# A pre-norm transformer layer on one core: repeated chunks and units written out in full, against the same bodies in hardware loops

## The chip, the cores and the metric

The kernel runs on 1 core of one Trainium2 chip. The metric is the device time of one execution in microseconds (us). Lower is better. The kernel before takes 2270.29 us, the median of 3 runs (2268.86 to 2285.2).

## What is computed

One layer, all in fp32: attention on the normalised input, added to the input, then a feed-forward block on the normalised sum, added again. 4 sequences of 2048 tokens, 256 features, 16 heads of 16.

```python
x = x + attn(layernorm(x))          # x: (4, 2048, 256)
x = x + ffn(layernorm(x))

def attn(x):
    q, k, v = split(x @ W_attn + b_attn, 3)        # 16 heads of 16
    scores = q @ k.T * 0.25                        # causal, 2048 x 2048 per head
    return softmax(scores) @ v @ W_proj + b_proj
def ffn(x):                                        # hidden width 1024
    h = bitlinear(x, w_fc) + gate * (x @ v.T @ fast_b.T @ u.T)
    r = maximum(h, 0)
    return bitlinear(r * r, w_proj)
def bitlinear(x, w):                               # weights rounded to -1, 0, 1
    scale = clip(mean(abs(w), axis=1), 1e-5)
    return x @ (clip(round(w / scale), -1, 1) * scale).T
```

## The kernel before

The program is written engine by engine: for each of the five engines a function issues its instructions in order, and the engines meet only at semaphores (`wait_ge(sem, value)`, `then_inc(sem, 1)`). Nothing schedules the work; the order in the code is the order on each engine. There are four stages, one after another, with a barrier between them:

- `build_prep` (L177): weights.
- `build_qkv` (L437): for each of 16 chunks of 512 tokens (4 sequences x 4 chunks), norm, transposes, q, k and v; q, k and v go to scratch in HBM. DVE norms, ACT and DVE split values into a high and a low part, PE multiplies.
- `build_attention` (L602): 16 units, each one sequence and four heads (`UNITS` = BATCH * GROUPS). A unit is 36 steps (`STEPS`, L65: 3, 7, 11 and 15 for its four chunks of queries). In a step PE forms scores of up to four heads, one bank of `ps_s` each (`BANKS` = 3 banks in a ring), ACT takes the exponential of each bank (L848) and frees it, and PE multiplies the probabilities of two steps ago with v (`values`, L980, `PV_BEHIND` = 2). Between these, `order(s, last)` (L112) places the maxima of a unit that comes 40 items later: PE forms scores of query rows in `ps_m` (L926), DVE reduces them (L871). POOL masks the diagonal (L786). SP loads q, k and v of the next unit and stores results.
- `build_mlp` (L1021): for each of 16 chunks, output projection, norm, hidden layer in eight parts (ACT relu L1178 and square L1183, DVE square L1144, POOL low part L1119), second product (PE, L1241).

Every engine walks the chunks through `over_chunks(eng, body)` (L144) and the units through `over_units(eng, body)` (L647). Both are Python loops over numbers, so each body is written out 16 times, and every semaphore value in a wait and every address is a constant of the instruction. The bodies also take a number that is held in a register: `uses` (L652), `zero` (L139), `early` (L660) and `await_` (L765) ask whether `n` is a Python integer. Buffers alternate by parity (`u`), so that two bodies in a row use fixed addresses in SBUF. Only DRAM addresses depend on `n` itself.

A wait value is a count since the start, for example the number of banks that ACT has taken:

```python
def taken(n, k):                                   # L668
    return OPENED_ROWS + USES * n + k + 1
act.wait_ge(ring_filled, taken(n, k))              # L847
act.activation(probs[:, s % RING, x], ps_s[:, k % BANKS], ACT.Exp).then_inc(ring_taken, 1)
```

An instruction of an engine can hold one wait itself. Where it needs two, the other becomes an instruction of its own ahead of it, which only waits (EVENT_SEMAPHORE in the trace); the function `wait_apart` (L364) makes such a one on purpose.

Of the kernel before, what the change touches and what calls it, by code (L numbers as in the profile page):

```python
# [45 lines left out]
UNITS = BATCH * GROUPS  # L46
# [97 lines left out]
def over_chunks(eng, body):  # L144

    total = BATCH * NCH
    for n in range(total):
        body(n, n // 2, n % 2, total - 1 - n)  # L150


# [284 lines left out]
def build_qkv(nc, io, keep, scr):  # L437

    with ExitStack() as ctx:
# [25 lines left out]
        @block.sync  # L465
        def _(sp):
            load(sp, 0, 0)
            load(sp, 1, 1)

            def body(n, used, u, left):  # L470
                for m in range(4):

                    sp.wait_ge(l_done, 4 * n + m + 1)
                    dst = (scr["q"] if m < KD else scr["k"]).rearrange("b a (f d) (c s) -> b f c d a s", f=KD, s=CH)
                    dst = dst[bass.ts(n // NCH, 1), m % KD, bass.ts(n % NCH, 1)].rearrange("o i d a s -> (o i d) a s")
                    sp.dma_start(dst, parts[u][:, m].bitcast(F32)).then_inc(parts_stored[u], 16)
                sp.wait_ge(v_copied, 2 * n + 2)
                dst = scr["v"].rearrange("b p (c t) g e -> b c p (t g e)", c=NCH)[bass.ts(n // NCH, 1), bass.ts(n % NCH, 1)]
                sp.dma_start(dst.rearrange("o i p e -> (o i p) e"), v_out[u][:].rearrange("p t h e -> p (t h e)")
                             ).then_inc(v_stored[u], 16)  # L480

            over_chunks(sp, body)
            for i in range(2):
                sp.wait_ge(parts_stored[i], 16 * 4 * uses)
                sp.wait_ge(v_stored[i], 16 * uses)
# [9 lines left out]
        def _(dve):  # L495
# [12 lines left out]
            def body(n, used, u, left):  # L508
# [12 lines left out]
                for i in range(2):  # L521
# [6 lines left out]
                    last.then_inc(v_copied, 1)  # L528

            over_chunks(dve, body)  # L530

        @block.scalar
        def _(act):
            norm.take_root(act, 0)
            copy_high(act, xn_t[0], ps_t, xt_ready, xt_copied, 0)
            norm.take_root(act, 1)

            def body(n, used, u, left):
                if left >= 2:


                    act.wait_ge(xn_ready, n + 1)
                    load(act, n + 2, u)
                if left >= 1:

                    copy_high(act, xn_t[1 - u], ps_t, xt_ready, xt_copied, KD * (n + 1))
                if left >= 2:
                    norm.take_root(act, n + 2)
                for m in range(4):
                    act.wait_ge(qk_ready, 4 * n + m + 1)  # L550
                    if m == 0 and not zero(used):

                        act.wait_ge(parts_stored[u], 16 * 4 * used)
                    act.activation(parts[u][:, m, 0], ps_qk[:, m], ACT.Identity, bias=keep["b_qk"][:, m:m + 1]
                                   ).then_inc(qk_copied, 1)

            over_chunks(act, body)
# [44 lines left out]
def build_attention(nc, io, keep, scr):  # L602

    with ExitStack() as ctx:
# [41 lines left out]

        def over_units(eng, body):  # L647

            for n in range(UNITS):
                body(n, n % 2, n == 0, n == UNITS - 1)  # L650

        def uses(n, u, by):  # L652

# [28 lines left out]
        def _(sp):  # L682
# [47 lines left out]
            def body(n, u, first, last):  # L730
# [20 lines left out]
                if last:  # L751
                    store_acc(n, NCH - 1)
                    store_recip(n, NCH - 1)

            over_units(sp, body)
            for i in range(2):
                sp.wait_ge(acc_stored[i], 16 * NCH * UNITS // 2)
# [3 lines left out]
        def _(pool):  # L761
# [31 lines left out]
            def body(n, u, first, last):  # L793
                for s in range(NS):
# [4 lines left out]
                    if s in DIAGONALS:  # L799
                        mask(n, s, last)  # L800

            over_units(pool, body)

        @block.scalar
        def _(act):
# [33 lines left out]
            def body(n, u, first, last):  # L839
# [16 lines left out]
                if last:  # L856
                    copy_acc(n, NCH - 1)

            over_units(act, body)

        @block.vector
# [445 lines left out]
```

## Time and profile before

| | |
|---|---|
| median of 3 runs | 2270.29 us |
| the profiled execution, its time | 2270.29 us |
| its span, first to last instruction | 2268.5 us |
| instructions in the trace | 40453 |
| mean granted TensorE clock | 0.953 |
| PE matmul busy | 2073.5 us (91%) |
| DVE busy | 1843.8 us (81%) |
| ACT busy | 1445.2 us (64%) |
| POOL busy | 470.6 us (21%) |

The span lies 1.8 us below the time of the same execution, which is also the median. Busy time is the time in which an engine had an instruction at work; register, branch and semaphore instructions do not count as busy. PE's matmuls overlap each other and their ends are modelled, so its share is not a share of its peak.

### The profile page before, as it was taken

To read this page: it belongs to the slowest core of one execution; us is meant where nothing else is said; L and a number is where in the kernel's file an instruction comes from. 1 tells how busy PE (TensorE), PEld (TensorE's weight loads), DVE (VectorE), ACT (ScalarE), POOL (GpSimd) and SP (SyncE) were. 2 spreads that over 40 slices of the span, in tenths; PEclk is the share of its full clock that TensorE was granted. 3 is DMA by queue.
4 is the path that set the end of the run, shared out by engine and by line. 5 is a ranking of instruction groups with operands and counts; after the bars stand their busy time and mean duration, and the time that the engine had idled before them with its cause. 6 is when DMAs were issued, how large, how long until landed. Compare 5 with 4: busy or idle time off the path is not lost. (4 is left out here: it accounts for less than half of the span.)

```text
span 2268.5 us, 40453 instructions
## 1 busy us (share of the span) xinstructions
PE 2073.5 (91%) x15605; PEld 1217.2 (54%) x15605; DVE 1843.8 (81%) x2413; ACT 1445.2 (64%) x2768; POOL 470.6 (21%) x621
## 2 busy tenths in 40 slices
PE   3996799999999999999999999999999488888888
PEld 2885344444444444444444444444443277777777
DVE  7995878888888888888888888888882288888776
ACT  1332078887877878777788788787788244444444
POOL 0000011111110111101111011110110256666664
PEclk8998589999999999998999999999999699999999
DMA  2998321221223112121121212222210212222220
GB/s 90 338 374 317 61 46 54 68 64 55 59 60 74 46 51 70 56 68 46 51 72 54 68 51 53 69 62 57 54 53 11 89 43 70 75 75 75 75 75 28
DMA packets 162976, 184.69 MB, mean 81 GB/s; under 512 B 41936, under 2 KB 102880, under 8 KB 160736
## 3 DMA queue, kind: packets, MB, share of 16 engines
q1 hardware_dynamic: 154112, 174.50, 26.2%
q10 hardware_dynamic: 8672, 7.60, 1.0%
q8 instruction: 123, 2.02, 0.4%
q14 instruction: 69, 0.57, 0.1%
HBM read 104.16 MB, written 76.02 MB: 79 GB/s over the span
## 5 line engine op out<-in xcount | busy, mean ns | idle before, releaser
L848 ACT ACTIVATE probs<-ps_s 128x512 f32<-128x512 f32 x2176 | 1148.6, 602 | 295.6 <-PE ps_s L961 281.8
L871 DVE TENSOR_REDUCE maxes<-ps_m 128x2 f32<-128x1024 f32 (+1 forms) x960 | 1134.2, 1217 | 175.7 <-PE ps_m L926 119.3
L961 PE MATMUL ps_s<-qs,ks 50*128 50x512 f32 (+3 forms) x2560 | 805.4, 413 | 9.8 <-ACT probs L848 9.8
L926 PE MATMUL ps_m<-ks,qs 48*128 48x512 f32 (+3 forms) x2560 | 723.3, 429 | 37.8 <-DMA ks<-ones 24.8
L961 PEld LDWEIGHTS ps_s<-qs,ks 50*128 50x128 f32 x2560 | 403.8, 188 | 490.1 <-ACT probs L848 455.0
L980 PE MATMUL ps_acc<-probs,vs 128*32 128x512 f32 (+3 forms) x5120 | 594.3, 546 | 11.9 <-ACT acc_sb L831 10.9
L926 PEld LDWEIGHTS ps_m<-ks,qs 48*128 48x128 f32 x2560 | 364.4, 191 | 140.6 <-DVE maxes L871 61.6
L786 POOL TENSOR_SCALAR_AFFINE_SELECT probs<-probs 128x512 f32<-128x512 f32 x256 | 158.3, 637 | 759.3 <-ACT probs L848 759.3
L1119 POOL TENSOR_TENSOR hid<-square,hid 128x512 fp32r<-128x512 f32 x128 | 196.1, 1552 | 186.3 <-DVE square L1144 177.3
L932 PE MATMUL ps_m<-mask_half,ident_half 64*128 64x128 bf16 x2048 | 211.2, 227 | 0.0
L980 PEld LDWEIGHTS ps_acc<-probs,vs 128*32 128x32 f32 x5120 | 108.9, 108 | 171.6 <-issue 108.2
L874 DVE TENSOR_REDUCE maxes<-ps_m 128x2 f32<-128x768 f32 (+1 forms) x256 | 161.7, 685 | 35.7 <-PE ps_m L932 35.7
L1144 DVE TENSOR_TENSOR square<-relu 128x512 f32<-128x512 f32 x128 | 135.0, 1074 | 59.2 <-ACT relu L1178 50.3
L1241 PE MATMUL ps_y<-w,hid 128*128 128x256 f32 x1024 | 142.4, 301 | 1.5 <-POOL hid L1119 1.4
L1241 PEld LDWEIGHTS ps_y<-w,hid 128*128 128x128 f32 x1024 | 137.4, 208 | 2.2 <-POOL hid L1119 2.1
L774 POOL CAST max_parts<-neg_max 128x16 fp32r<-128x16 f32 x64 | 12.7, 198 | 603.3 <-DVE neg_max L880 603.3
L1178 ACT ACTIVATE relu<-ps_h 128x512 f32<-128x512 f32 x128 | 76.3, 596 | 68.8 <-PE ps_h L158 60.0
L156 PE MATMUL ps_h<-mxn_t,w 128*128 128x512 f32 x256 | 105.7, 413 | 2.6 <-DVE mxn_t L434 1.4
L932 PEld LDWEIGHTS ps_m<-mask_half,ident_half 64*128 64x128 bf16 x2048 | 96.4, 98 | 14.2 <-issue 3.0
L157 PE MATMUL ps_h<-mxn_t,w 128*128 128x512 f32 x256 | 103.5, 404 | 0.0
L158 PE MATMUL ps_h<-mxn_t,w 128*128 128x512 f32 x256 | 102.1, 399 | 0.0
L1183 ACT ACTIVATE hid<-relu 128x512 fp32r<-128x512 f32 x128 | 81.0, 633 | 4.1
(126 smaller groups left out, 1589.7 us busy)
## 6 DMA issues: line engine op xcount, KB each, us to landing
qs<-q_scr SPq DMA_DIRECT2D x384, 64.0 KB, 2.7
ks<-k_scr SPq DMA_DIRECT2D x384, 64.0 KB, 2.8
q_scr<-parts SPq DMA_DIRECT2D x32, 512.0 KB, 4.3
k_scr<-parts SPq DMA_DIRECT2D x32, 512.0 KB, 5.7
v_scr<-v_out SPq DMA_DIRECT2D x16, 1024.0 KB, 7.5
vs<-v_scr SPq DMA_DIRECT2D x16, 1024.0 KB, 6.1
o_scr<-acc_sb SPq DMA_DIRECT2D x64, 256.0 KB, 2.9
o_in<-o_scr SPq DMA_DIRECT2D x32, 256.0 KB
```

The source lines that it names most:

```text
L156: pe.matmul(out, sh, mh, start=start, stop=False)
L786: pool.affine_select(out=tile, in_=tile, compare_op=ALU.is_ge, fill=0.0, base=0, pattern=[[0, GH], [1, P]], channel_multiplier=-1).then_in ...
L848: act.activation(probs[:, s % RING, x], ps_s[:, k % BANKS], ACT.Exp).then_inc(ring_taken, 1)
L871: last = dve.tensor_reduce(maxes[c % 2][:, :, pairs, tt, i], banks, AX.X, ALU.max)
L874: last = dve.tensor_reduce(maxes[c % 2][:, :, p, tt, i], ps_m[:, 2 * slot:2 * slot + 2, col:col + width], AX.X, ALU.max)
L926: last = pe.matmul(ps_m[:, 2 * slot + r, col:col + width], qs[par][rows, c, p, tt * P:(tt + 1) * P], ks[par][rows, i, p, 0:width], start=T ...
L932: last = pe.matmul(ps_m[:, 2 * slot + r, col + width - P:col + width], ident_half[rows, half], mask_half[rows, half], start=False, stop=(h ...
L961: last = pe.matmul(ps_s[:, k % BANKS, at:at + width], ks[u][rows, j // TT, p, j % TT * P:(j % TT + 1) * P], qs[u][rows, c, p, q0:q0 + widt ...
L980: last = pe.matmul(ps_acc[h * VW:(h + 1) * VW, q0:q0 + width], vs[u][:, j, h], probs[:, s % RING, h % banks_of(s), at:at + width], start=( ...
L1119: pool.tensor_tensor(hid[:, 1, m], square[:, m], hid[:, 0, m].bitcast(F32), ALU.subtract).then_inc(low_done, 1)
L1144: dve.tensor_tensor(square[:, m], relu[:, m], relu[:, m], ALU.mult).then_inc(square_done, 1)
L1241: last = pe.matmul(ps_y[:, i, (tt % 2) * DIM:(tt % 2 + 1) * DIM], hid[:, a, m, tt * P:(tt + 1) * P], keep["w2"][:, m], start=(m == 0 and a ...
```

## The change

Both walkers are written as hardware loops over pairs of bodies. `over_chunks` writes chunks 0, 1, 14 and 15 out and runs chunks 2 to 13 in a loop of 6 turns; `over_units` writes units 0 and 15 out and runs units 1 to 14 in a loop of 7 turns. Inside a loop `i` is a register, so `n` = 2i + u is an expression of it, and so is each wait value and each DRAM address that depends on `n`. Nothing else is changed; line numbers after L152 move up by 5, and after L655 by 8.

```diff
     total = BATCH * NCH
-    for n in range(total):
+    for n in (0, 1):
+        body(n, 0, n, total)
+    with eng.Fori(1, total // 2 - 1) as i:
+        for u in range(2):
+            body(2 * i + u, i, u, total)
+    for n in (total - 2, total - 1):
         body(n, n // 2, n % 2, total - 1 - n)
@@
         def over_units(eng, body):
 
-            for n in range(UNITS):
-                body(n, n % 2, n == 0, n == UNITS - 1)
+            body(0, 0, True, False)
+            with eng.Fori(0, (UNITS - 2) // 2) as i:
+                body(2 * i + 1, 1, False, False)
+                body(2 * i + 2, 0, False, False)
+            body(UNITS - 1, 1, False, True)
```

The compute instructions of each engine keep their order. What is new stands between them. On PE, at the start of unit 1 in the attention stage, before (`ps_s` are the scores, `ps_m` the scores for the maxima; the semaphores in brackets are what a row and a pure wait ahead of it wait for):

```order
L926 MATMUL ps_m<-ks,qs 128x512 [waits stack_in0_3,slot_freed]
L926 MATMUL ps_m<-ks,qs 128x512
L961 MATMUL ps_s<-qs,ks 128x512 [waits rows_in0,ring_taken]
L961 MATMUL ps_s<-qs,ks 128x512 [waits ring_taken]
L926 MATMUL ps_m<-ks,qs 128x512 [waits slot_freed]
L926 MATMUL ps_m<-ks,qs 128x512
```

and the same place now, at the head of the loop:

```order
L934 MATMUL ps_m<-ks,qs 128x512
L655 UNCONDITIONAL_BRANCH
L655 ISA
L963 ISA [waits ring_taken]
L969 MATMUL ps_s<-qs,ks 128x512 [waits rows_in0]
L955 REGISTER_ALU
L969 MATMUL ps_s<-qs,ks 128x512 [waits ring_taken]
L927 ISA
L934 MATMUL ps_m<-ks,qs 128x512 [waits slot_freed]
L934 MATMUL ps_m<-ks,qs 128x512
```

Each new wait value is made by a REGISTER_ALU (one addition or multiplication) or an ISA row (several at once) ahead of the instruction that uses it. At the first matmul of the unit the wait for the bank (`ring_taken`) has moved from the matmul onto a register instruction, and the wait for the row data (`rows_in0`) onto the matmul. The loop ends with:

```order
L934 MATMUL ps_m<-ks,qs 128x512 [waits stack_in1_3,slot_freed]
L934 MATMUL ps_m<-ks,qs 128x512
L655 REGISTER_ALU
L655 COMPARE_AND_BRANCH
L969 MATMUL ps_s<-qs,ks 128x512 [waits rows_in0,ring_taken]
```

On ACT, some steps into a unit, before (`probs` is the ring of probabilities, `acc_sb` the copied sums of a finished chunk):

```order
L848 ACTIVATE probs<-ps_s 128x512 [waits ring_filled,pv_done]
L848 ACTIVATE probs<-ps_s 128x512 [waits ring_filled] x3
L831 COPY acc_sb<-ps_acc 128x512 [waits sums_in0,acc_stored0,pv_done]
L848 ACTIVATE probs<-ps_s 128x512 [waits ring_filled,pv_done]
L848 ACTIVATE probs<-ps_s 128x512 [waits ring_filled] x3
```

and in the loop, the copy and the exponentials around it:

```order
L856 ACTIVATE probs<-ps_s 128x512 [waits ring_filled]
L835 ISA
L837 ISA [waits pv_done]
L838 REGISTER_ALU [waits acc_stored1]
L839 COPY acc_sb<-ps_acc 128x512 [waits sums_in1]
L852 REGISTER_ALU
L855 REGISTER_ALU [waits pv_done]
L856 ACTIVATE probs<-ps_s 128x512 [waits ring_filled]
L855 REGISTER_ALU
L856 ACTIVATE probs<-ps_s 128x512 [waits ring_filled]
```

Every exponential has its own addition ahead of it and keeps its wait for `ring_filled`. In the last stage, ACT at the start of a chunk (`mxn_t` is the turned norm, `relu` and `hid` parts of the hidden layer), before:

```order
L417 ACTIVATE root_mlp<-var_mlp 128x4 [waits norm_chain_mlp]
L427 CAST mxn_t<-mps_t 128x512 [waits turned] x2
L1178 ACTIVATE relu<-ps_h 128x512 [waits square_done,hid_ready]
L1183 ACTIVATE hid<-relu 128x512 [waits y_ready,relu_done]
L1178 ACTIVATE relu<-ps_h 128x512 [waits square_done,hid_ready]
```

and at the head of the loop, in the first of its two bodies:

```order
L151 UNCONDITIONAL_BRANCH
L151 ISA
L432 CAST mxn_t<-mps_t 128x512 [waits turned]
L431 REGISTER_ALU
L432 CAST mxn_t<-mps_t 128x512 [waits turned]
L1182 ISA
L1185 ISA [waits hid_ready]
L1186 ACTIVATE relu<-ps_h 128x512 [waits square_done]
L1191 ACTIVATE hid<-relu 128x512 [waits y_ready,relu_done]
L1182 REGISTER_ALU
L1185 REGISTER_ALU [waits hid_ready]
L1186 ACTIVATE relu<-ps_h 128x512 [waits square_done]
```

Here the wait for the product (`hid_ready`) has moved from the relu onto a register instruction ahead of it. In the second body of the loop it stays on the relu.

## Rows read from the trace of the kernel before

**Rows 1.** The page: span, busy time by engine, and one group of weight loads.

```profile
span 2268.5 us, 40453 instructions
...
PE 2073.5 (91%) x15605; PEld 1217.2 (54%) x15605; DVE 1843.8 (81%) x2413; ACT 1445.2 (64%) x2768; POOL 470.6 (21%) x621
...
L961 PEld LDWEIGHTS ps_s<-qs,ks 50*128 50x128 f32 x2560 | 403.8, 188 | 490.1 <-ACT probs L848 455.0
```

**Rows 2.** Windows by stage: prep, qkv, attention, feed-forward (columns as named).

```profile
core 0: us, PE busy (x) PEld busy (x) DVE busy (x) ACT busy (x) POOL busy (x), PEclk, DMA share, GB/s
0.00:36.40 36.40, 16.36 (x53) 9.53 (x53) 28.93 (x45) 6.99 (x14) 1.64 (x11) 1.00 0.31 96
36.40:279.00 242.60, 189.63 (x1084) 151.19 (x1086) 192.91 (x493) 61.97 (x116) 4.53 (x7) 0.82 0.77 261
279.00:1777.00 1498.00, 1467.54 (x12170) 707.65 (x12168) 1256.29 (x1300) 1183.54 (x2302) 183.70 (x380) 0.99 0.21 56
1777.00:2268.50 491.50, 400.01 (x2304) 348.86 (x2304) 365.66 (x576) 192.75 (x337) 280.76 (x224) 0.91 0.24 69
```

**Rows 3.** Timeline of the last unit: one step (start, length, engine, line, operation).

```profile
1754.13 0.29 PEld L961 LDWEIGHTS ps_s<-qs,ks 50*128 50x128 f32 x3 [0.84 <-ACT probs L848]
...
1754.67 2.07 ACT L848 ACTIVATE probs<-ps_s 128x512 f32<-128x512 f32 x4 [0.53 <-PE ps_s L961]
1755.32 0.18 PEld L961 LDWEIGHTS ps_s<-qs,ks 50*128 50x128 f32 x1 [0.89 <-ACT probs L848]
...
1755.74 1.07 PE L980 MATMUL ps_acc<-probs,vs 128*32 128x512 f32 x8
1756.73 0.29 PEld L961 LDWEIGHTS ps_s<-qs,ks 50*128 50x128 f32 x3 [0.84 <-ACT probs L848]
```

**Rows 4.** Longest waits of the whole execution (us in total, times, longest).

```profile
PEld ps_s L961 <- ACT probs L848: 455.0, 769, 1.7
ACT probs L848 <- PE ps_s L961: 281.8, 529, 17.3
...
ACT relu L1178 <- PE ps_h L158: 60.0, 18, 4.2
...
DVE square L1144 <- ACT relu L1178: 50.3, 59, 3.6
...
PEld ps_m L926 <- issue: 43.6, 49, 1.7
```

**Rows 5.** The chain that ended last, in a stretch of the feed-forward stage.

```profile
1958.23 0.02 issue
1958.25 0.61 ACT relu L1178
1958.86 0.02 issue
1958.88 1.30 DVE square L1144
1960.18 0.02 issue
1960.20 0.02 POOLq L1118
1960.22 0.09 issue
1960.31 0.71 POOL hid L1119
```

**Rows 6.** The page: the two queues that carry instructions, and two small loads.

```profile
q8 instruction: 123, 2.02, 0.4%
q14 instruction: 69, 0.57, 0.1%
...
ks<-k_scr SPq DMA_DIRECT2D x384, 64.0 KB, 2.8
...
sums<-acc_sb SPq DMA_DIRECT2D x256, 2.0 KB, 1.7
```

**Rows 7.** Windows around the first unit, for the granted clock.

```profile
282.00:306.00 24.00, 24.00 (x112) 11.79 (x114) 15.29 (x15) 14.20 (x29) 2.88 (x6) 0.51 0.16 39
306.00:330.00 24.00, 23.87 (x226) 12.30 (x219) 21.90 (x24) 19.12 (x38) 2.87 (x6) 1.00 0.30 58
```

## The prediction

> **What bounds the kernel now.** I read the page first: PE is busy for 91% of the span, DVE 81%, ACT 64% [rows 1]. Then the windows by stage: of 2268.5 us, prep takes 36.4, the q/k/v stage 242.6, attention about 1498 and the feed-forward stage 491.5 [rows 2]. Attention decides. Its timeline shows what a step is made of. Even in the last unit, where no maxima are left to compute, a step takes 2.60 us, from one load of score weights at 1754.13 to the next at 1756.73 [rows 3]. The reader is to see a ring of two engines there: PE loads score weights at 1754.13; ACT starts four exponentials 0.54 us later, at 1754.67; 0.65 later the first has freed a bank and PE loads again (1755.32); 0.42 later the products with v begin (1755.74); after 0.99 of them the next scores come (1756.73). 0.54 + 0.65 + 0.42 + 0.99 = 2.60. ACT works 2.07 of the 2.60 and idles 0.53. The list of waits says the same over the whole run: PE's score weights wait 455.0 us for the exponentials, ACT 281.8 us for scores [rows 4]. So attention is bound by how fast a semaphore passes between PE and ACT plus the work on that ring, and anything added on the ring counts 36 times a unit. The feed-forward stage is a chain through all engines: relu, square, low part, each 0.02 us after the last, but 0.02 + 0.09 = 0.11 us where an instruction that only waits (POOLq) stands between [rows 5]. That 0.11 is the one price in this trace for a wait that the engine's queue does not hold itself.
>
> **The change, part by part.** It removes no computation and no wait, and keeps the order of the compute instructions. It adds register instructions, moves some waits onto them, and adds branches. The sum is made against the profiled execution: 2268.5 of span and 1.8 around it are 2270.3, the same as the median of the runs shown.
>
> *Additions ahead of engine instructions.* In two units of the attention loop the order has 354 REGISTER_ALU rows on ACT, 444 on PE, 138 on DVE. Per step of ACT that is about 5, one ahead of each exponential. The trace of before holds no register addition, so I bound it. From below: nothing, if the addition is done while the engine still works at earlier instructions. ACT's exponentials follow each other every 0.5 us (four in 2.07 [rows 3]), and PE's score weights wait up to 0.89 us for ACT, so there is time ahead of each; the work that hides an addition is the exponential or the matmul before it. I do not price a gain, since nothing is taken off an engine. From above: each hand-over on the ring pays 0.11 instead of 0.02, that is 0.09 more. There are two per step, PE to ACT and ACT to PE, and 14 looped units x 36 = 504 steps: 504 x 2 x 0.09 = 91 us. I take zero: the additions have no wait of their own, and the instruction that uses the value still holds the wait itself. 91 is kept for a rival.
>
> *Waits moved onto register instructions.* These do have a price, where the wait is the late one. On PE in attention 18 waits for `ring_taken` in two units move onto a register instruction or share one (chunk starts, row transposes), 7 x 18 = 126 in all. Before, PE's score weights waited for ACT in 769 of 2560 cases [rows 1, 4], 0.30. 126 x 0.30 x 0.09 = 3.4 us; from 0 (all early) to 11 (all late). The queue behind such a wait is all of PE, the scores first, so ACT would wait too. On ACT and DVE in the feed-forward loop, the first body of each turn moves `hid_ready` and `relu_done` in this way, 6 turns x 8 = 48 each. Late before: relu 18 and square 59 [rows 4] of 16 x 8 = 128 each, together 0.60. 48 x 0.60 x 0.09 = 2.6 us, from 0 to 9. Waits on POOL become pure waits with an increment in attention; POOL is busy 184 of 1498 us there [rows 2], and the products that use its masks come two steps later. I cost that at nothing; if the two steps did not cover it, 0.1 per mask on 12 diagonal steps a unit would be 17 us.
>
> *DRAM addresses.* SP computes them in registers, 19 REGISTER_ALU and 55 ISA rows for two units, beside 178 transfers. At 0.11 each that is 8 us of SP in about 187 us, hidden by the loads being a unit ahead. Zero; were it late, 4 us a unit.
>
> *Branches back.* Fori turns 6, 7 and 6 times, so it jumps back 5 + 6 + 5 = 16 times, on each engine by itself, without a barrier. The two long ones matter: the attention body has on PE (12170 + 12168) / 16 x 2 = 3042 matmul and load instructions [rows 2] plus 460 register ones. Instructions come to the core by transfer: 2.02 MB in 123 packets of 16 KB on q8 [rows 6], which for 31210 PE instructions is 65 bytes each. So a pass is 0.23 MB, 14 packets, and the head of the loop is that far behind at the jump. I assume that it must be fetched again. A packet takes 0.4% x 16 x 2268.5 / 123 = 1.2 us of an engine [rows 6]. Bounds for one such fetch: 0 if what is already queued on PE and ACT covers it; 2.8 (landing of a 64 KB load) + 1.2 = 4.0 if nothing does. I take the landing of the smallest transfer, 1.7 us [rows 6], once, since PE and ACT jump near the same time. A ring that is bound by latency does not make up for a stop: 6 x 1.7 = 10.2 us, from 0 to 24. The ten jumps in the short loops (chunk loops; on PE some 240 and 600 instructions) I take as resident, two sequencer instructions each at 0.11: 10 x 0.22 = 2.2 us, from 0 to 10 x 1.7 = 17 if each misses.
>
> The Trainium skill, Runtime: NRT & Kernel Launch, section Instruction fetch mechanics, speaks against this change: fetching ahead is purely sequential, a taken branch to a target outside the two pages held stalls until the page has come, and so full unrolling is preferred. The steady 16 KB packets agree with paging; no jump in this trace shows a stall. By that rule the ten short jumps may miss too, where a body crosses a page, and the sum would be 15 us higher. The Trainium skill, Advanced Engine Details and Errata, section Control Flow Timing, gives about 108 ns for a compare-and-branch; by it the ten jumps are 1.1 us, an estimate.
>
> Sum: 0 + 3.4 + 2.6 + 0 + 10.2 + 2.2 = 18.4 us. 2270.3 + 18.4 = 2288.7, I say 2289 (0.8% more).
>
> **The rivals.** *Register waits are not held by the engine's queue.* If an instruction with a wait against a register is only handed over once the value is reached, every hand-over pays 0.09 more: 91 us on the attention ring, and a chunk of the other stages has about 15 dependent steps in its code (8 waits in the norm alone, then turn, copies, relu, square, low part, product): 24 looped chunks x 15 x 0.09 = 32. With the 18.4: 2270.3 + 91 + 32 + 18 = 2412, slower by 6%. For it: the trace of before has no such wait, so nothing excludes it, and the ring has no slack [rows 3]. Against it: the order leaves the wait on the engine's instruction. It decides as soon as a hand-over costs more than 0.02 us extra (504 x 2 x 0.02 = 20 us).
>
> *Each jump back costs the clock as well.* From 282 to 306 us the granted clock was 0.51, the lower level of 1.2 GHz, after a stretch in which PE waited between its matmuls; from 306 on it was 1.00, that is 2.4 GHz [rows 7]. In the slow stretch 112 matmuls ran in 24 us, in the fast one 226, so 24 us of it lose 12. If a stop of 4.0 us sets off half such a spell, 6 us, six jumps cost 6 x (4.0 + 6) = 60, the short ones 17, the moved waits 6: 2353. For it: attention starts with such a spell. Against it: PE's queue may cover the stop.
>
> *The loop helps the instruction supply.* 43.6 us of PE's time ahead of `ps_m` are put to "issue", with no semaphore behind it [rows 4]. If that is waiting for instructions and loops end it, the time is 2270 + 18 - 44 = 2245, faster. Against it: 0.5% of the DMA time is spent on instructions [rows 6], and the long body streams as before.
>
> **How the numbers follow.** My forecast, additions hidden and one short fetch a jump, spans 2270 (all lower bounds) to 2310 and has 0.57. Register waits at the sequencer: 0.17. Jumps with clock: 0.19. Supply: 0.07. A measurement of this kernel tells about 1% from no change, 23 us, so 2293 is the bound. Of the forecast's 0.57 some 0.12 lie above it. Slower by over 1%: 0.12 + 0.17 + 0.19 = 0.48; faster: 0.07; within: 0.45. The range starts at 2263, a little below no change since the supply case is unlikely, and goes to 2385, which takes in the jump case and a register wait of 0.07 instead of 0.09, and leaves out the rest of that rival. The forecast's own range is 2270 to 2310.
>
> **What would show it.** Right: steps inside a unit still 2.60 us, a gap of 1 to 3 us on ACT and PE at six unit boundaries, the feed-forward chunks longer by under 0.5 us. The first rival: every step 0.1 to 0.3 us longer than 2.60 in the looped units, and 2.60 still in the last. The second: a granted clock below 1 after each pair of units. The third: less "issue" ahead of `ps_m`. I am wrong if the looped steps differ from those of units 0 and 15 by more than 0.05 us, or if no stop shows at the jumps.

## The result and the profile after

The changed kernel takes 2333.9 us (median of 4 runs, 2324.5 to 2345.2), the kernel before 2269.6 beside it: 1.0269 times as long, 95% interval 1.0205 to 1.0333. The profiled execution took 2325.4 with a span of 2323.3, 54.8 more than the span of before. Its page, against [rows 1, 6]:

```profile
span 2323.3 us, 49864 instructions
...
PE 2116.0 (91%) x15605; PEld 1235.1 (53%) x15605; DVE 1847.2 (80%) x2413; ACT 1446.2 (62%) x2768; POOL 469.9 (20%) x621
...
q8 instruction: 132, 2.16, 0.4%
q14 instruction: 129, 1.06, 0.1%
...
L969 PEld LDWEIGHTS ps_s<-qs,ks 50*128 50x128 f32 x2560 | 416.4, 194 | 510.3 <-ACT probs L856 445.2
```

The reader is to see that no engine has more instructions of work, yet PE is busy for 42.5 us more, with the same 15605 matmuls. Matmuls that are the same but longer point to a lower clock, and the mean granted clock is 0.932 against 0.953. The instruction queues carry 9 and 60 packets more. The windows by stage, against [rows 2], and then the stretch around one jump back, the one behind unit 4:

```profile
36.40:279.00 242.60, 189.43 (x1078) 150.88 (x1078) 191.96 (x492) 62.73 (x116) 4.46 (x7) 0.83 0.77 261
279.00:1825.00 1546.00, 1507.84 (x12170) 723.25 (x12170) 1258.67 (x1300) 1183.40 (x2302) 183.71 (x380) 0.95 0.20 55
664.00:757.30 93.30, 92.31 (x791) 45.21 (x788) 81.90 (x86) 74.32 (x145) 11.54 (x24) 1.00 0.21 60
757.30:762.40 5.10, 3.24 (x26) 1.41 (x28) 2.60 (x4) 2.12 (x5) 2.24 (x5) 1.00 0.05 11
762.40:775.00 12.60, 11.08 (x63) 5.36 (x59) 6.76 (x6) 6.41 (x14) 2.50 (x4) 0.52 0.01 3
775.00:855.80 80.80, 80.44 (x670) 38.66 (x664) 70.39 (x73) 64.14 (x126) 6.56 (x15) 0.99 0.24 68
```

The q/k/v stage is as before, and attention has all of it: 1546 us against 1498, granted clock 0.95 against 0.99. The four narrow windows are one jump. Before it PE is busy and at 1.00 (2.4 GHz). In the next 5.1 us it works only 3.24. Then come 12.6 us at 0.52, practically the lower level of 1.2 GHz, in which only 63 matmuls run, and behind them the clock is back. PE's rows of the timeline there:

```profile
757.76 1.06 PE L988 MATMUL ps_acc<-probs,vs 128*32 128x512 f32 x8
758.75 0.50 PE L934 MATMUL ps_m<-ks,qs 48*128 48x512 f32 x2
761.12 0.61 PE L969 MATMUL ps_s<-qs,ks 50*128 50x512 f32 x2 [1.86 <-issue]
...
762.05 0.94 PE L988 MATMUL ps_acc<-probs,vs 128*32 128x384 f32 x9
764.31 0.65 PE L988 MATMUL ps_acc<-probs,vs 128*32 128x128 f32 x7 [1.31 <-issue]
764.89 0.79 PE L969 MATMUL ps_s<-qs,ks 50*128 50x512 f32 x1
```

There are two stops, not one, and both are put to "issue": no semaphore is behind them. The second comes 33 instructions behind the head of the loop, in the middle of a group of 16 products with v. What the branch itself took, by engine (the instructions of line 655; ns, shortest, median and longest, the last turn included), and the same for the short loops on PE (line 151):

```profile
L655 SPq COMPARE_BRANCH  x7: 40/50/54, 546.3 to 1713.4; - x7
...
L655 PEldq COMPARE_BRANCH  x7: 83/3530/3957, 560.0 to 1726.8; - x7
...
L655 ACTq COMPARE_BRANCH  x7: 40/45/59, 560.6 to 1727.4; - x7
...
L655 DVEq COMPARE_BRANCH  x7: 55/63/74, 562.0 to 1728.8; - x7
...
L151 PEldq COMPARE_BRANCH  x12: 76/208/235, 89.8 to 2267.8; - x12
```

On PE the fetch stands in the branch: 3.27 to 3.96 us at the six jumps, 83 ns where it falls through. On the other engines the branch is short and the gap stands behind it: the next instruction starts 2.50 to 2.94 us later on ACT, 2.80 to 3.08 on DVE, 4.36 to 4.92 on SP, but 0.23 to 0.27 on POOL. So POOL's body (130 instructions) and every short loop (38 to 130 instructions on those engines, 241 and 604 on PE, next instruction 0.17 to 0.33 us later) are still held at the jump, and DVE's 319, SP's 371, ACT's 663 and PE's 3560 are not.

Two things did not change. A step inside a looped unit takes 2.61 us, as before:

```profile
830.69 2.07 ACT L856 ACTIVATE probs<-ps_s 128x512 f32<-128x512 f32 x4 [0.68 <-PE ps_s L969]
833.30 2.06 ACT L856 ACTIVATE probs<-ps_s 128x512 f32<-128x512 f32 x4 [0.55 <-PE ps_s L969]
```

And the longest waits of the feed-forward stage stand as in [rows 4]; what has grown is ACT's waiting for scores (281.8 before) and "issue":

```profile
ACT probs L856 <- PE ps_s L969: 325.3, 492, 17.3
...
ACT relu L1186 <- PE ps_h L163: 62.3, 18, 4.8
...
PEld ps_m L934 <- issue: 50.2, 53, 1.7
DVE square L1152 <- ACT relu L1186: 48.8, 58, 3.6
...
PEld ps_s L969 <- issue: 31.6, 70, 2.6
```

**Where the time went.** I put the start times of the 2176 exponentials of both traces side by side and took the difference of each interval. Almost everywhere it is 0.05 us or less. At the six jumps: 13.5 us in the interval across the jump (1.9 to 2.6 each), 12.9 in the next six (the second stop), and 31.5 behind them, in intervals that are longer by 1.0 to 1.6 us each (half clock; about 4 us at four jumps, 8 at two). That is 57.9. Against it stand 10.5 us of half clock that the profiled execution of before had at the start of units 0, 8 and 14 and this one had not or less; 1.2 us are new at the end of unit 15. 48.7 of attention, 0.8 ahead of it and 5.3 behind are the 54.8.

### The profile page after: what moved, and what is told of

It reads as the page before. It is cut to its first block and busy times, and to the rows that moved or that the text cites. A ratio compares the mean times of both kernels' runs of the same rounds, so it can differ in the third digit from the quotient of the medians.

```text
span 2323.3 us, 49864 instructions
## 1 busy us (share of the span) xinstructions
PE 2116.0 (91%) x15605; PEld 1235.1 (53%) x15605; DVE 1847.2 (80%) x2413; ACT 1446.2 (62%) x2768; POOL 469.9 (20%) x621
## 5 line engine op out<-in xcount | busy, mean ns | idle before, releaser
L969 PE MATMUL ps_s<-qs,ks 50*128 50x512 f32 (+3 forms) x2560 | 825.4, 423 | 20.3 <-issue 11.5
L934 PE MATMUL ps_m<-ks,qs 48*128 48x512 f32 (+3 forms) x2560 | 740.1, 437 | 38.5 <-DMA ks<-ones 25.0
L969 PEld LDWEIGHTS ps_s<-qs,ks 50*128 50x128 f32 x2560 | 416.4, 194 | 510.3 <-ACT probs L856 445.2
L988 PE MATMUL ps_acc<-probs,vs 128*32 128x512 f32 (+3 forms) x5120 | 614.2, 562 | 10.2 <-ACT acc_sb L839 7.1
L934 PEld LDWEIGHTS ps_m<-ks,qs 48*128 48x128 f32 x2560 | 372.0, 195 | 144.7 <-DVE maxes L879 57.9
```

The costliest lines, as they stand in the source:

```text
L934: last = pe.matmul(ps_m[:, 2 * slot + r, col:col + width], qs[par][rows, c, p, tt * P:(tt + 1) * P], ks[par][rows, i, p, 0:width], start=T ...
L969: last = pe.matmul(ps_s[:, k % BANKS, at:at + width], ks[u][rows, j // TT, p, j % TT * P:(j % TT + 1) * P], qs[u][rows, c, p, q0:q0 + widt ...
L988: last = pe.matmul(ps_acc[h * VW:(h + 1) * VW, q0:q0 + width], vs[u][:, j, h], probs[:, s % RING, h % banks_of(s), at:at + width], start=( ...
```

## The experiments

Every kernel was timed beside the kernel before on the same chip. The three last columns are worked out for the profiled execution of each, as above: "stop" is the added time in the interval across the unit's boundary and the next six, "half clock" that of the intervals behind them (for a jump or wait in the middle of a unit: the three intervals around it, and those behind), "late" what was added in the second half of unit 15, which no jump is near. The sums hold to some 0.5 us, and they go by place: where the clock falls within the first seven intervals, what that costs stands under "stop". Not in the columns are spells of half clock, worth 1.4 to 5.2 us each, that most traces, the one of before too, have at up to three unit starts with no jump or added wait near (e_chunks in units 2, 9 and 15). They are too rare to make a fall at six places of six.

| kernel | units loop on | us (before) | ratio, 95% | stop | half clock | late |
|---|---|---|---|---|---|---|
| changed kernel | all | 2333.9 (2269.6) | 1.0269, 1.0205 to 1.0333 | 26.4 | 31.5 | 1 |
| e_chunks | none | 2282.6 (2279.8) | 0.9993, 0.9943 to 1.0043 | 0 | 0 | 0 |
| e_pe_loop | PE | 2311.1 (2279.8) | 1.0133, 1.0057 to 1.0210 | 19.4 | 12.3 | 17 |
| e_pe_flat | ACT, DVE, POOL, SP | 2327.4 (2279.8) | 1.0198, 1.0116 to 1.0280 | 10.9 | 37.3 | 9 |
| e_pad34 | all | 2305.0 (2279.8) | 1.0123, 1.0029 to 1.0217 | 19.0 | 16.9 | 13 |
| e_stall_start | none | 2295.2 (2272.0) | 1.0131, 1.0075 to 1.0187 | 15.3 | 0 | 0 |
| e_stall_mid | none | 2318.4 (2272.0) | 1.0212, 1.0155 to 1.0269 | 16.3 | 28.9 | 0 |
| e_mid | all, 5 jumps | 2308.9 (2272.0) | 1.0153, 1.0096 to 1.0211 | 15.3 | 19.8 | 13 |
| e_pe_act_flat | DVE, POOL, SP | 2317.7 (2272.0) | 1.0231, 1.0155 to 1.0307 | 10.2 | 32.3 | 10 |
| e_sp_pool | POOL, SP | 2283.3 (2273.6) | 1.0062, 1.0028 to 1.0097 | 0 | 0 | 0 |
| e_dve_flat | PE, ACT, POOL, SP | 2333.4 (2273.6) | 1.0249, 1.0182 to 1.0316 | 26.0 | 39.2 | 17 |
| e_stall_dve | none | 2315.8 (2273.6) | 1.0196, 1.0153 to 1.0239 | 8.4 | 41.6 | 13 |
| e_four | all, 2 jumps | 2300.6 (2273.6) | 1.0077, 1.0030 to 1.0125 | 8.6 | 14.0 | 17 |

Theory 1 was that PE's own jump costs it all, theory 2 that it is those of ACT, DVE and SP.

**e_chunks: only the short loops.**

```diff
         def over_units(eng, body):
-            body(0, 0, True, False)
-            with eng.Fori(0, (UNITS - 2) // 2) as i:
...
+            for n in range(UNITS):
+                body(n, n % 2, n == 0, n == UNITS - 1)
```

> Only the loops over chunks are kept (q/k/v and feed-forward), on all engines; the 16 units of attention are written out as before. Theory 1 (all of the loss is in the six jumps back of the attention loop): the time of before, 2270 us, 2262 to 2280. Rival (short loops or their register waits cost as well): each chunk that runs in a loop longer than before, 10 jumps x 1.7 = 17 us or more, 2285 and up.

0.9993: the time of before. The chunk loops, their ten jumps and the waits moved onto register instructions in them cost nothing that can be measured; the interval allows 0.4%.

**e_pe_loop and e_pe_flat: PE alone loops, or all but PE.** `all_units` is the loop written out; in e_pe_loop the chunks are written out too.

```diff
# e_pe_loop: the same for pool, act and dve
-            over_units(sp, body)
+            all_units(body)
# e_pe_flat
-            over_units(pe, body)
+            all_units(body)
```

> Only PE loops, and only over the units of attention; ACT, DVE, POOL and SP have all units written out, and the chunks are written out on every engine. Theory 1 (PE's own jump costs it, two stops of about 2 us and a spell of half clock behind them, some 58 us in all): 2325 us, 2315 to 2340. Theory 2 (the long bodies of ACT, DVE and SP stop at their jumps, 2.5 to 4.9 us each, and PE's is covered by its queue): 2270 to 2280.

> The changed kernel with PE's 16 units written out; ACT, DVE, POOL and SP still loop over the units, and the chunk loops stay. Theory 1: PE makes no jump back, ACT is late by the 1 to 2 us that its queue does not cover, and the clock stays up: 6 x 1 to 6 x 2 = 6 to 12 us more than before, 2276 to 2285. Theory 2 (the jumps of ACT, DVE and SP are what costs): 2320 or more.

Both theories fell. PE alone gives 1.0133, half of the loss; but with PE written out the loss is still 1.0198. There the stop is short, 0.8 to 1.3 us across the boundary, as I had expected of ACT, and 0.3 to 1.5 in the next six intervals, and yet the clock falls behind all six. I had priced a short stop without the clock.

**e_pad34: the head of the loop is moved by 34 instructions.**

```diff
             MASKS = sum(len(STEPS[i][2]) for i in DIAGONALS)
+            for _ in range(68):
+                pe.wait_ge(ones_set, 1)
             pe.wait_ge(fixed_in, 16 * FIXED)
```

> The changed kernel with 34 more instructions on PE once, ahead of the attention loop (68 waits for a semaphore that is long up, two to an instruction), in a time in which PE waits anyway. They move the head of PE's loop by 34 instructions. Theory 1 with the reading that instructions come in blocks of 256 (16 KB) and that the head now stands 33 instructions ahead of the end of its block: the second stop after each jump goes, 6 x 2 = 12 us less than the changed kernel, 2322 us, and down to 2300 if the half clock behind it goes too. Rival (the second stop is a wait for another engine or comes wherever the head stands): the time of the changed kernel, 2334, with both stops in the trace.

1.0123 against 1.0269; the two intervals overlap a little, so the trace has to decide. The branch takes as long (3.47 to 3.83 us), and this is the same jump, behind unit 4:

```profile
752.17 1.06 PE L988 MATMUL ps_acc<-probs,vs 128*32 128x512 f32 x8
753.16 0.50 PE L934 MATMUL ps_m<-ks,qs 48*128 48x512 f32 x2
755.50 0.61 PE L969 MATMUL ps_s<-qs,ks 50*128 50x512 f32 x2 [1.83 <-issue]
...
756.39 1.20 PE L988 MATMUL ps_acc<-probs,vs 128*32 128x384 f32 x16
757.52 0.79 PE L969 MATMUL ps_s<-qs,ks 50*128 50x512 f32 x1
```

The first stop is there, the second is not: the 16 products run through. A block of 256 instructions fits both: with its head 33 instructions ahead of a block's end the changed kernel would have to wait for the next block as well. The Trainium skill, Runtime: NRT & Kernel Launch, section Instruction fetch mechanics, has instructions come in 16 KiB blocks of 256, fetched ahead only in sequence; the trace agrees, with the stop that goes when the head is moved by 34. And with one stop instead of two a long spell of half clock follows three of six jumps only (4.1, 7.5 and 4.1 us). At the first it costs 1.4; behind the fourth the clock is at 0.53 for some 3 us, which costs about 1.5 and stands under "stop"; behind the fifth it stays up.

**e_stall_start and e_stall_mid: a stop of PE without any loop.** Theory 3 was now that a jump costs its stop, and the clock falls because a unit's start is a weak place. In the kernel before, PE's order gets, at step 0 or at step 20 of six units:

```diff
                 for s in range(NS):
+                    if n in (3, 5, 7, 9, 11, 13) and s == 0:
+                        for _ in range(66):
+                            pe.wait_ge(ones_set, 1)
                     for what, x in order(s, last):
```

> The kernel before, no loop anywhere, with 33 more instructions on PE at the start of units 3, 5, 7, 9, 11 and 13 (66 waits for a semaphore that is long up, two to an instruction, 0.106 us each, so 3.5 us in which PE's sequencer hands nothing on, as at a jump back). Theory 3 (a jump costs its stop of about 2 us, and the half clock comes from the stop, at a place in the unit where PE has little to do and where the kernel before already falls in units 0, 8 and 14): 2.2 us at each place and 4 to 8 us of half clock behind it, 6 x 7 = 42, 2312 us. Rival (the half clock has to do with the jump or the fetch itself): the clock stays up, 6 x 2.2 = 13, 2283 us.

> The same 33 instructions on PE in the same six units, but ahead of step 20 of 36 and not at the start. Theory 3: the stop of 2.2 us stays, the clock does not fall there: 6 x 2.2 = 13, 2283 us. Rival (the clock falls behind a stop wherever it stands): 2312 us, as with the stop at the start.

The place in theory 3 was wrong. At the start the wait costs 1.8 to 1.9 us. Behind it the clock stays up in units 3, 5 and 13; in units 7, 9 and 11 it falls, but for some 3 us only, and that is the 1.3 to 1.4 us more that these three take. In the middle the wait costs 2.5 to 2.9 us, and the clock falls in six of six, at 3.2 to 6.3 us each. Windows with the wait at the start, of unit 5 from just ahead of it, and of unit 7 just behind it:

```profile
750.00:754.00 4.00, 2.44 (x17) 0.88 (x16) 2.56 (x4) 1.30 (x3) 2.04 (x5) 1.00 0.00 0
754.00:758.00 4.00, 4.00 (x43) 2.50 (x43) 3.35 (x3) 3.62 (x8) 0.83 (x2) 1.00 0.02 4
758.00:770.00 12.00, 11.22 (x84) 4.54 (x81) 10.08 (x10) 10.31 (x21) 1.86 (x3) 1.00 0.12 35
...
940.30:944.30 4.00, 4.00 (x31) 2.16 (x27) 1.53 (x2) 2.30 (x5) 0.54 (x2) 0.57 0.00 0
```

and with it in the middle, of unit 5:

```profile
803.00:807.00 4.00, 4.00 (x32) 1.75 (x25) 3.61 (x5) 2.83 (x7) 0.42 (x2) 1.00 0.03 7
807.00:812.00 5.00, 2.72 (x20) 1.21 (x18) 3.58 (x3) 2.46 (x5) 1.86 (x3) 0.88 0.27 71
812.00:826.00 14.00, 14.00 (x106) 7.28 (x106) 7.43 (x8) 8.28 (x17) 0.64 (x1) 0.68 0.13 36
```

What this shows: a stop alone, with no branch and no fetch of a target, is enough for the half clock. The shorter stop at a unit's start gave in the profiled execution no spell or a short one. Whether the place or the length of the stop makes the difference is not shown, since both differ. Nor is this the whole loss of e_stall_start: its profiled execution is the fastest of its four (2284.3 us, mean granted clock 0.951), and the others took 2294.9 to 2308.1 at 0.937 to 0.944, so they lost more clock, at places that no trace shows.

**e_mid: the loop turned by 20 steps.**

```diff
             body(0, 0, True, False)
-            with eng.Fori(0, (UNITS - 2) // 2) as i:
-                body(2 * i + 1, 1, False, False)
+            body(1, 1, False, False, 0, HALF)
+            with eng.Fori(0, (UNITS - 4) // 2) as i:
+                body(2 * i + 1, 1, False, False, HALF, NS)
                 body(2 * i + 2, 0, False, False)
...
+                body(2 * i + 3, 1, False, False, 0, HALF)
```

> The changed kernel with the attention loop turned by 20 steps on every engine: a turn goes from step 20 of an odd unit to step 19 of the next odd one, 6 turns, 5 jumps back; the chunk loops stay. Theory 3: five stops of 2.2 us, or 4.4 with a block boundary close behind the head, and no fall of the clock: 2270 + 11 to 22 = 2281 to 2292. Rival (stop and half clock come together anywhere): 5 x (4 + 5) = 45, 2315.

Between the two, and nearer the rival: 15.3 + 19.8 = 35 us for five jumps, 7.0 each against 9.7 in the changed kernel. The clock falls behind all five. Moving the jump is no cure.

**e_pe_act_flat and e_sp_pool: which of the other engines.** In e_pe_act_flat `all_units` stands on PE and ACT, in e_sp_pool on PE, ACT and DVE; the difference between them is DVE's loop alone.

> The changed kernel with the 16 units written out on PE and ACT; DVE, POOL and SP still loop over them (bodies of 319, 130 and 371 instructions), and the chunk loops stay. Theory 3: no stop on the ring of PE and ACT; DVE's stop of 2.8 us delays the maxima by less than their lead: 2270, up to 2280. Rival (DVE's or SP's jump starves PE of its filling work and brings the clock down): six spells of 4 to 8 us, 2300 or more.

> The changed kernel with the units written out on PE, ACT and DVE; only POOL and SP still loop over them, and the chunk loops stay. Theory 4 (the stop of DVE's jump, 2.8 to 3.1 us, starves PE of the maxima that fill its time, and its clock falls to half): with DVE written out the loss is gone, 2270 to 2278 us. Rival (SP's jump, 4.4 to 4.9 us, or POOL's does it): 2317, as with DVE in the loop.

DVE's loop alone costs nearly as much as all loops together: 1.0231 with it, 1.0062 without it, 1.0269 with all. The timeline of e_pe_act_flat behind unit 4 shows the path. DVE first; its branch is at 760.9 and the next instruction starts 3.0 us behind it, so the 1.86 of waiting that the row puts to PE is DVE's own:

```profile
760.84 1.23 DVE L884 TENSOR_REDUCE maxes<-ps_m 128x2 f32<-128x1024 f32 x1 [0.49 <-PE ps_m L939]
761.98 0.19 DVE L893 TENSOR_REDUCE neg_max<-maxes 128x16 f32<-128x48 f32 x1
764.03 4.62 DVE L884 TENSOR_REDUCE maxes<-ps_m 128x2 f32<-128x1024 f32 x4 [1.86 <-PE ps_m L939]
...
765.31 0.19 PEld L939 LDWEIGHTS ps_m<-ks,qs 48*128 48x128 f32 x2 [2.13 <-DVE maxes L884]
...
766.08 0.60 ACT L861 ACTIVATE probs<-ps_s 128x512 f32<-128x512 f32 x1 [1.55 <-PE ps_s L974]
```

PE issues in order. At its head stands a product for the maxima whose bank DVE has not freed; it waits 2.13 us, and the scores queued behind it wait too, so ACT idles 1.55. That is the stop of 1.5 to 1.8 us ahead of the seventh exponential of each unit behind a jump. Then the clock goes, 5 to 7 us behind the unit's first exponential; the kernel before's own spells in units 8 and 14 begin there too (5.2 and 5.3 us). PE's windows, and the stretch of e_sp_pool that answers to the last two:

```profile
757.00:761.00 4.00, 4.00 (x41) 2.09 (x41) 3.00 (x6) 2.51 (x5) 1.22 (x2) 1.00 0.01 4
761.00:765.00 4.00, 2.39 (x28) 1.15 (x24) 2.14 (x3) 3.15 (x6) 1.64 (x4) 1.00 0.02 4
765.00:777.00 12.00, 10.95 (x70) 4.64 (x72) 7.63 (x8) 6.26 (x13) 1.86 (x3) 0.72 0.01 2
```

```profile
752.00:756.00 4.00, 4.00 (x44) 2.36 (x42) 4.00 (x5) 3.63 (x8) 1.65 (x4) 1.00 0.00 0
756.00:768.00 12.00, 11.22 (x85) 4.66 (x82) 10.09 (x10) 10.30 (x21) 1.86 (x3) 1.00 0.08 25
```

SP's jump (4.4 to 4.9 us) and POOL's are harmless in the profile; the ratio of 1.0062 leaves up to 1% that the profiled execution does not show, and that stays open. It is the fastest of its six, with a mean granted clock of 0.955 against 0.941 to 0.950 in the others, so it is not shown that these two never cost any clock.

**e_stall_dve: DVE's stop without a loop.**

```diff
             def body(n, u, first, last):
+                if n in (3, 5, 7, 9, 11, 13):
+                    for _ in range(58):
+                        dve.wait_ge(ones_set, 1)
                 for s in range(NS):
```

> The kernel before, no loop anywhere, with 29 more instructions on DVE at the start of units 3, 5, 7, 9, 11 and 13 (58 waits for a semaphore that is long up, two to an instruction, some 0.1 us each, so about 2.9 us in which DVE starts nothing). Theory 4: no stop at the boundary, but a spell of half clock from the fifth exponential on, 5 to 9 us in each of the six units: 2270 + 6 x 7 = 2312 us. Rival (it is the loop's fetching or its register waits, not DVE's stop): 2270 to 2275.

29 x 0.098 = 2.8 us of waiting on DVE, and 1.0196. The interval across the boundary is not longer; the seventh exponential is late by 1.3 to 1.7 us, and behind it the clock falls in six of six, 50.0 us in all. Unit 5:

```profile
756.00:760.00 4.00, 4.00 (x47) 2.04 (x44) 3.28 (x5) 2.95 (x6) 1.54 (x3) 1.00 0.00 0
760.00:764.00 4.00, 2.82 (x30) 1.49 (x28) 1.87 (x3) 3.15 (x6) 1.64 (x4) 1.00 0.01 2
764.00:776.00 12.00, 10.51 (x60) 4.89 (x60) 7.19 (x7) 5.58 (x12) 1.86 (x3) 0.63 0.02 3
```

This is the plainest of the runs. 2.8 us on an engine that is not on the ring become 1.4 us on it, through PE's order, and 8.3 with the half clock (50.0 / 6). The profiled execution is the longest of its four; over all four the kernel loses 45 us, with an interval of 35 to 54.

**e_dve_flat: all but DVE loop.**

> The changed kernel with DVE's units alone written out; PE, ACT, POOL and SP loop. Theory 4: the stops of PE and ACT stay (2.3 at the unit's boundary and 2 at the block boundary, 6 x 4.3 = 26), the half clock behind them gets rarer, as where PE alone looped (12 us in six jumps against 32 in the changed kernel): 2270 + 26 + 12 = 2308 us. Rival (PE's and ACT's stops alone bring the clock down each time): the changed kernel's 2334.

The rival held: 1.0249, no less than the changed kernel within the intervals. (Its profiled execution, 2348.8 us, was the longest of its four.) Theory 4 took the engines' shares as a sum, and they are not one. The stops are the changed kernel's (26.0 against 26.4): where PE stands anyway, DVE's stop lies beside it. And PE's and ACT's stops bring the clock down behind all six jumps as DVE's does. With PE alone in the loop a long spell followed three jumps of six, and one of some 3 us two more. ACT's loop was not run alone, so its share is open.

**e_four: two jumps instead of six.**

```diff
-            with eng.Fori(0, (UNITS - 2) // 2) as i:
-                body(2 * i + 1, 1, False, False)
-                body(2 * i + 2, 0, False, False)
-            body(UNITS - 1, 1, False, True)
+            with eng.Fori(0, (UNITS - 4) // 4) as i:
+                for k in range(1, 5):
+                    body(4 * i + k, k % 2, False, False)
+            for n in range(UNITS - 3, UNITS):
+                body(n, n % 2, False, n == UNITS - 1)
```

> The changed kernel with four units in a turn of the attention loop, 3 turns, so two jumps back, behind units 4 and 8, and units 13 to 15 written out behind it. The loss goes by jumps: 2/6 of the changed kernel's 64 us, 21, 2291 us (2283 to 2298). Rival (what is lost goes by the length of the looped part or by register instructions): 12 of 14 looped units still loop, 2325.

2300.6, 27 us above its before where 21 were expected, a ratio whose interval reaches from 7 to 28 us. In the profile the two jumps cost 8.6 + 14.0 = 22.6, 11 each. The loss goes by jumps, not by looped instructions.

## Why the prediction was right and where it was wrong

The time, 2334, lies in the range of 2263 to 2385, and "slower by over 1%" had the larger chance by a little. But the forecast itself, 2289 with a range of its own of 2270 to 2310, missed by 45 us: 18.4 us were added up, and 64 came. That the range holds 2334 is owed to the room left for the rivals and not to the mechanism of the forecast. The case that came is the second rival, "each jump back costs the clock as well", given 0.19 and 2353; its sum is too high by the 17 us for short jumps and the 6 for moved waits, which came to nothing.

- *Additions at zero*: right. A step of a looped unit is 2.61 us as before, and units between two jumps are as long as before within 0.1, where neither trace has a spell. The first rival (register waits not held by the queue, 2412) is refuted by the same rows.
- *Moved waits, 3.4 + 2.6*: too high; no row shows them. Units and chunks that carry them are not longer, and e_chunks is at 0.9993.
- *DRAM addresses at zero*: right; SP computes them in e_sp_pool, and its attention is 1.6 us shorter than that of before, not longer.
- *Six long jumps, 6 x 1.7 = 10.2, from 0 to 24*: the step that failed. The sentence was "I take the landing of the smallest transfer, 1.7 us, once". The branch took 3.5 us on PE, of which 2.25 reached the ring (the queued work covers the rest), and a second stop of 2.1 followed at the block boundary: 26.4 in all, above my upper bound. And the sum had no term for the clock, 31.5 us. In the rival both stood with nearly the right size: 4.0 of stop (4.4 measured) and 6 of clock (5.3).
- *PE and ACT jump near the same time, so one fetch*: right for them, but it left out DVE. I had looked only for what is on the ring. e_pe_act_flat shows that DVE's loop alone brings most of the loss, and e_stall_dve that a stop of DVE is enough for it.
- *Ten short jumps, 2.2, from 0 to 17*: 0.2 us each on PE's sequencer, all covered: nothing. The Trainium skill, Advanced Engine Details and Errata, section Control Flow Timing, has 108 ns for a compare-and-branch; the trace has 207 to 235 ns on PE where it jumps within what is held, 76 to 83 where it falls through, and 45 to 74 on ACT and DVE, and the measurement decides. The reading of the Trainium skill, Runtime: NRT & Kernel Launch, section Instruction fetch mechanics, by which the short loops may miss as well did not come true for bodies of 38 to 604 instructions; its warning of a stall at a target that is not held came true in the long one.
- *The third rival, a better supply of instructions*: refuted. "Issue" ahead of `ps_m` is 50.2 us, 43.6 before.
- *The signs named*: the steps of 2.60, six gaps of 1 to 3 us and chunks that are not longer were there (but for one looped chunk of 1.4 us more; e_stall_start, without any loop, has one of 1.1 more); so was the sign of the second rival, a granted clock below 1 after each pair of units.

Not settled: why the clock falls behind some stops and not behind others of the same length. With PE alone in the loop the fourth jump stopped the ring for 2.4 us and the clock stayed up, and behind the fifth, also 2.4 us, came a long spell. Nor whether a head at a block's start on PE with DVE written out would do better than e_pad34: that was not tried. No version beats the kernel before; e_chunks, with fewer instructions, equals it.

## What to carry to other kernels

Before a long stretch of code is rolled into a loop, count the instructions of a turn on each engine, and price every jump of a body that is not held at the stop of each engine (here 2.5 to 4.9 us) and, where PE runs near its full share, a spell of half clock behind it (here mostly 3 to 9 us of added time), also where the engine that stops is not PE (here DVE). Ask of every engine, also one that is off the critical path, which instruction of PE's order waits for it and what is queued behind. Short bodies (here up to 130 instructions, 604 on PE) loop at no cost that was measured, and a loop with few jumps in relation to its work loses little (1.0077 with two).

## What the runs showed of the hardware

- A jump whose target is not held, in the changed kernel: 3.3 to 4.0 us on PE, 2.5 to 2.9 on ACT, 2.8 to 3.1 on DVE, 4.4 to 4.9 on SP. With a head close ahead of a block's end PE stops twice. 34 instructions of padding took the second stop away; the ratio was 1.0123 with them and 1.0269 without.
- A wait for a semaphore that is long up costs 0.106 us of PE's sequencer and 0.098 of DVE's (two waits to an instruction); a register addition 0.03 to 0.04.
- PE's clock falls behind stops as short as 1.3 us on the ring (DVE standing for 2.8), and 5 to 9 us more are lost at half clock (e_stall_dve). Behind six stops of 1.8 to 1.9 us at a unit's start (e_stall_start, one execution) it stayed up in three and fell for some 3 us in three.
- A spell that no jump is near: in the last unit, where PE has no maxima to form, 8 of the 12 experiments ran half clock through the last 6 to 12 steps, which added 9 to 17 us. Here it is in e_four, and below it the same 30 us of the kernel before, which was spared:

```profile
1754.00:1784.00 30.00, 27.91 (x96) 7.44 (x96) 0.25 (x1) 16.79 (x33) 0.00 (x0) 0.54 0.03 9
```

```profile
1736.00:1766.00 30.00, 24.92 (x138) 7.74 (x137) 0.25 (x1) 24.35 (x48) 0.27 (x1) 1.00 0.03 10
```

PE does 96 matmuls in 30 us instead of 138. Such spells, and those of 5 us at the start of a unit that the kernel before has too, are probably what spreads its own runs from 2259 to 2295 us; that was not tested.
